# Score pairs interleaved with the projections of the next half batch; the queries' low part against the rows of high keys alone

### Which function is being tuned?

```python
def _L0_xattn_ref(xq, xkv, Wq, Wkv, Wout, bout):
    q = (xq @ Wq.T).reshape(B, SQ, NUM_HEADS, HEAD_DIM)
    kv = (xkv @ Wkv.T).reshape(B, SKV, 2, NUM_HEADS, HEAD_DIM)
    k, v = (kv[:, :, 0], kv[:, :, 1])
    att = jax.nn.softmax(jnp.einsum('bxhd,byhd->bhxy', q, k) * scale, axis=-1)
    x = jnp.einsum('bhxy,byhd->bxhd', att, v).reshape(B, SQ, H)
    return x @ Wout.T + bout
...
x = x + _L0_xattn_ref(_layernorm(x, axis=-1), ctx_1024, L0_xattn_Wq, L0_xattn_Wkv, L0_xattn_Wout, L0_xattn_bout)
```

### What was edited?

There are no stages in a batch any more. A step is half a batch's projections (the keys and values of 8 heads), cut into four periods, one for each chunk of 3, 3, 3 and 4 token tiles. In each period TensorE also takes one whole pair of heads of the half batch before, in the order of `PE_STEPS`. Transposed tiles, keys and values share three banks in rotation, each freed when its low part has been made; the transposed probabilities go back into the banks of their scores. Values are computed in 256 columns, two tiles to a bank; keys in 384 columns (450 at the end). Three tiles of each batch are loaded and transposed twice. The low part of the queries is multiplied with the 64 rows that hold high keys only, no longer with the low keys as well. These rows alternate between the upper and the lower half from chunk to chunk, and scores are issued for two banks at a time, high parts first. The query splits are made for each pair. `Wout` is loaded at the start of the mixer, not at the end of the attention; the reciprocals are stored in an order in which four neighbours are contiguous.

```diff
--- before.py
+++ after.py
-NTILE = len(TILES)
...
-SBANKS = 4
-ET_LAST = 512 - P
-SB = (SKV + 1 - ET_LAST) // (SBANKS - 1)
-S_AT = [(SBANKS - 1 - j) * SB for j in range(SBANKS)]
-SBN = [SKV - S_AT[0]] + [SB] * (SBANKS - 1)
+SBANKS = len(CHUNKS)
...
+SBN = [sum(TOKENS[i] for i in chunk) for chunk in CHUNKS]
...
-PE_STEPS = [("turn", 0, 0), ("mix", -1, 1), ("mix", -1, 2), ("scores", 1, 1), ("turn", 0, 1), ("scores", 1, 0), ("scores", 1, 2),
-            ("scores", 1, 3), ("turn", 0, 2), ("mix", -1, 3), ("turn", 0, 3), ("mix", 0, 0)]
-ACT_STEPS = [("high", -1, 2), ("products", -2, 0), ("exp", 0, 0), ("exp", 0, 1), ("high", 0, 0), ("high", -1, 3), ("exp", 0, 2),
...
+
+
+PERIODS = len(CHUNKS)
+STEPS = 2 * B + 1
+ALL_PAIRS = B * PAIRS
+CT_TILES = 10
+FIRST = len(CHUNKS[0])
...
+PE_STEPS = [("scores", 0), ("turn", 0), ("keys", 0), ("probs", 0), ("turn", 1), ("keys", 1), ("probs", 1), ("probs", 2), ("turn", 2),
+            ("values", 0), ("probs", 3), ("turn", 3), ("values", 1), ("mix", 0)]
+ACT_STEPS = [("products", 0), ("turn", 0), ("exp", 0), ("exp", 1), ("exp", 2), ("exp", 3), ("keys", 0), ("high", 0), ("turn", 1),
+             ("keys", 1), ("high", 1), ("high", 2), ("turn", 2), ("values", 0), ("high", 3), ("turn", 3), ("values", 1)]
+DVE_STEPS = [("max", 0), ("max", 1), ("max", 2), ("max", 3), ("turn", 0), ("keys", 0), ("low", 0), ("turn", 1), ("keys", 1),
+             ("low", 1), ("low", 2), ("turn", 2), ("values", 0), ("low", 3), ("turn", 3), ("values", 1)]
+
+
+def chunk_of(s, i):
+
+    return i if s % 2 == 0 else (i + 1) % PERIODS
...
         k2 = sb("k2", [P, PAIRS, SKVE], F32R)
...
-        e = sb("e", [P, 2, SKV])
-        e2 = sb("e2", [P, NTILE + 1, 2, 2, SQ], F32R)
...
-        qb_hi = sb("qb_hi", [P, PAIRS, P], F32R)
-        qb_lo = sb("qb_lo", [P, PAIRS, P], F32R)
...
+        qb_hi = sb("qb_hi", [P, 2, P], F32R)
+        qb_lo = sb("qb_lo", [P, 2, P], F32R)
...
+        av = sb("av", [P, 2, 2, SQ])
         o = sb("o", [P, 2, G, SQ])
         s_ps = ctx.enter_context(nc.psum_tensor("s_ps", [P, SBANKS, 512], F32))
...
-                    sp.dma_start(inv_dram[bass.ds(b, 1), h, :].rearrange("a (k x) -> x (a k)", x=SQ),
-                                 inv[h * SQ:(h + 1) * SQ, :], allow_slow_non_contiguous=True).then_inc(o_out, 16)
...
+                    sp.dma_start(inv_dram[b:b + 1, h, :, :, :].rearrange("a u x k -> x (a u) k"),
+                                 inv[h * SQ:(h + 1) * SQ, :].rearrange("x (u k) -> x u k", u=2)).then_inc(o_out, 16)
...
+            def bank_of(n):
+
+                if n >= BANKS:
+                    pe.wait_ge(low_done, n - BANKS + 1)
+                return proj[n % BANKS]
+
+            def turn(n):
+
+                b, i = TURNED[n]
+                tok = TOKENS[i]
+                pe.wait_ge(ctx_in[n % RING], 16 * (n // RING) + 16)
+                out = bank_of(before("turn", n))
                 for d in range(DC):
-                    mm = pe.transpose(t_bank(i)[:, d * P:d * P + n], ring[place][0:n, off // P, d * P:(d + 1) * P], ident[0:n, 0:n])
-                mm.then_inc(t_done, 1)
+                    mm = pe.transpose(out[:, d * P:d * P + tok], ring[n % RING][0:tok, d * P:(d + 1) * P], ident[0:tok, 0:tok])
+                mm.then_inc(filled, 1)
 
             def split3(out, w_hi, w_lo, m_hi, m_lo, first, last):
...
+            def keys(s, i, k):
+
+                c, at = chunk_of(s, i), place_of(s, i)
+                out = bank_of(before("keys", s, i, k))
+                pe.wait_ge(low_done, before("turn", last_turned(s, i)) + 1)
+                g = 2 * (s % 2) + k
+                for d in range(DC):
+                    w, m = (slice(None), d, slice(g * P, (g + 1) * P)), (slice(None), d, slice(at * P, at * P + width(c)))
+                    mm = split3(out[:, 0:width(c)], wkv_hi[w], wkv_lo[w], cT_hi[m], cT_lo[m], d == 0, d == DC - 1)
+                mm.then_inc(filled, 1)
+
+            def values(s, i, k):
+
+                c, at = chunk_of(s, i), place_of(s, i)
+                out = bank_of(before("values", s, i, k))
+                for x, t in enumerate(CHUNKS[c][2 * k:2 * k + 2]):
+                    n, col = TOKENS[t], (at + 2 * k + x) * P
                     for d in range(DC):
-                        w = (slice(None), d, slice(g * P, (g + 1) * P))
-                        m = (slice(None), c % 2, d, slice(0, n))
-                        mm = split3(s_ps[:, g, 0:n], wkv_hi[w], wkv_lo[w], cT_hi[m], cT_lo[m], d == 0, d == DC - 1)
-                mm.then_inc(k_done, 1)
...
-            def scores(b, p, j):
-                if p:
-                    pe.wait_ge(exp_done, b * PAIRS * SBANKS + (p - 1) * SBANKS + j + 1)
-                if p and j == 0:
-                    pe.wait_ge(e_lo_done[0], b * PAIRS + p)
-                n = SBN[j] + SBN[j] % 2
-                k = k2[:, p, S_AT[j]:S_AT[j] + n]
-                pe.matmul(s_ps[:, j, 0:n], qb_hi[:, p, :], k, start=True, stop=False)
-                pe.matmul(s_ps[:, j, 0:n], qb_lo[:, p, :], k, start=False, stop=True).then_inc(s_done, 1)
...
+            def scores(gp):
+
+                p = gp % PAIRS
+                pe.wait_ge(qb_done, 8 * gp + 8)
+                if p % PERIODS == 0:
+                    pe.wait_ge(low_done, before("keys", gp // PERIODS, PERIODS - 1, 1) + 1)
+                for two in ((0, 1), (2, 3)):
+                    for j in two:
+                        if gp:
+                            pe.wait_ge(e_lo_done, (gp - 1) * SBANKS + j + 1)
+                        n = width(j)
+                        pe.matmul(s_ps[:, j, 0:n], qb_hi[:, gp % 2, :], k2[:, p, S_AT[j]:S_AT[j] + n], start=True, stop=False)
+                    for j in two:
+                        n, rows = width(j), high_rows(p, j)
+                        pe.matmul(s_ps[:, j, 0:n], qb_lo[rows, gp % 2, :], k2[rows, p, S_AT[j]:S_AT[j] + n], start=False, stop=True).then_inc(s_done, 1)
+
+            def turn_probs(gp, u):
+
+                pe.wait_ge(exp_done, gp * SBANKS + u + 1)
+                for k, i in enumerate(CHUNKS[u]):
+                    n = TOKENS[i]
+                    mm = pe.transpose(s_ps[0:n, u, k * P:(k + 1) * P], e[:, i * P:i * P + n], ident[:, :])
+                mm.then_inc(et_done, 1)
+
+            def mix(gp):
+
+                p = gp % PAIRS
+                if gp:
+                    pe.wait_ge(av_read, gp)
+                if p % PERIODS == 0:
+                    pe.wait_ge(low_done, before("values", gp // PERIODS, PERIODS - 1, 1) + 1)
+                for u in range(SBANKS):
+                    pe.wait_ge(e_lo_done, gp * SBANKS + u + 1)
+                    for i in CHUNKS[u]:
+                        n = TOKENS[i]
+                        mm = pe.matmul(av_ps[:, 0:256], v2[0:n, i, 2 * p:2 * p + 2, :, :].rearrange("t h s d -> t (h s d)"),
+                                       e2[0:n, i, :, :, :].rearrange("t h s x -> t (h s x)"),
+                                       start=(i == CHUNKS[0][0]), stop=(i == CHUNKS[-1][-1]))
+                mm.then_inc(av_done, 1)
+
+            pe.wait_ge(zeroed, 4)
+            for n in range(FIRST):
+                turn(n)
+            for s in range(STEPS):
+                for i in range(PERIODS):
+                    turns, gp = list(turned_in(s, i)), PERIODS * (s - 1) + i
+                    for what, k in PE_STEPS:
+                        if what == "turn" and k < len(turns):
+                            turn(turns[k])
+                        elif what == "keys" and s < 2 * B:
+                            keys(s, i, k)
+                        elif what == "values" and s < 2 * B:
+                            values(s, i, k)
+                        elif what == "scores" and gp >= 0:
+                            scores(gp)
+                        elif what == "probs" and gp >= 0:
+                            turn_probs(gp, k)
+                        elif what == "mix" and gp >= 0:
+                            mix(gp)
+
+        def turned_out(n):
...
+        def keys_to(s, i, k, sub, part):
+
+            pair, c = 4 * (s % 2) + 2 * k + sub, chunk_of(s, i)
+            return k2[high_rows(pair, c) if part == 0 else high_rows(pair + 1, c), pair, tokens(c)]
...
```

More of the change, by code:

```diff
@@ new lines @@
+TURNED = [(0, t) for t in CHUNKS[0]]
+TURNED_IN, PLACES, LAST_TURNED = {}, [place_of(0, 0) + x for x in range(FIRST)], {(0, 0): FIRST - 1}
+for _s in range(STEPS):
+    for _i in range(PERIODS):
+        _to = turned_chunk(_s, _i)
+        TURNED_IN[_s, _i] = range(0)
+        if _to:
+            _tiles = CHUNKS[chunk_of(*_to)]
+            TURNED_IN[_s, _i] = range(len(TURNED), len(TURNED) + len(_tiles))
+            TURNED += [(_to[0] // 2, t) for t in _tiles]
+            PLACES += [place_of(*_to) + x for x in range(len(_tiles))]
+            LAST_TURNED[_to] = len(TURNED) - 1
+        if _s % 2 and _i < PERIODS - 1 and _s < 2 * B:
+            LAST_TURNED[_s, _i] = LAST_TURNED[_s - 1, _i + 1]
```

(214 more changed lines are left out.)

368 lines of the change are left out of this document (79 added, 289 removed).

### What does the profiler show before the change?

One profiled execution on the slowest core, in us unless ns is written; L12 is line 12 of the kernel. 1 busy time (PEld: TensorE's weight loads), 2 busy tenths in 40 slices (PEclk: granted clock), 3 DMA queues, 4 the chain that ended last, 5 costly groups with the idle time before them and its releaser, 6 DMA issues. The chain is left out here.

```text
span 2533.4 us, 37106 instructions
## 1 busy us (share of the span) xinstructions
PE 2313.5 (91%) x15164; PEld 2078.0 (82%) x15164; DVE 1279.1 (50%) x2319; ACT 1153.9 (46%) x2822; POOL 354.1 (14%) x457
## 2 busy tenths in 40 slices
PE   7999999999999999999999999999999774599995
PEld 6989888888888888888888889898989643399995
DVE  5464646465656555565656464646464647500002
ACT  2363736464646455555546464636363621011110
POOL 2002020101111020202020202020202047200001
PEclk9999999999999999999999999999999977699998
DMA  5102011110102020101020202020202061177773
GB/s 198 41 7 55 8 54 21 42 36 26 37 25 38 24 45 17 45 17 47 15 53 9 53 9 53 9 60 2 61 1 53 5 186 43 64 254 245 250 251 116
DMA packets 105593, 163.21 MB, mean 64 GB/s; under 512 B 24640, under 2 KB 35392, under 8 KB 105296
## 3 DMA queue, kind: packets, MB, share of 16 engines
q1 hardware_dynamic: 101328, 149.82, 19.6%
q0 software_dynamic: 4096, 11.02, 1.6%
HBM read 145.02 MB, written 15.79 MB: 63 GB/s over the span
## 5 line engine op out<-in xcount | busy, mean ns | idle before, releaser
L625 DVE TENSOR_TENSOR k<-s_ps,k 64x512 fp32r<-64x512 f32 (+1 forms) x384 | 273.3, 712 | 372.6 <-ACT k L551 366.5
L416 PE MATMUL s_ps<-cT_hi,wkv_hi 128*128 128x256 f32 (+1 forms) x1536 | 448.2, 292 | 10.0 <-DVE cT_lo L620 10.0
L417 PE MATMUL s_ps<-cT_lo,wkv_hi 128*128 128x256 f32 (+1 forms) x1536 | 441.0, 287 | 0.0
L418 PE MATMUL s_ps<-cT_hi,wkv_lo 128*128 128x256 f32 (+1 forms) x1536 | 440.2, 287 | 0.0
L551 ACT ACTIVATE k<-s_ps 64x512 fp32r<-64x512 f32 (+1 forms) x384 | 235.0, 612 | 408.3 <-PE s_ps L418 403.6
L416 PE MATMUL ve_ps<-wkv_hi,cT_hi 128*128 128x512 f32 (+1 forms) x832 | 336.2, 404 | 0.0
L417 PE MATMUL ve_ps<-wkv_lo,cT_hi 128*128 128x512 f32 (+1 forms) x832 | 327.8, 394 | 0.0
L418 PE MATMUL ve_ps<-wkv_hi,cT_lo 128*128 128x512 f32 (+1 forms) x832 | 327.3, 393 | 0.0
L556 ACT ACTIVATE e<-s_ps,neg_max 128x406 f32<-128x406 f32 (+1 forms) x512 | 299.7, 595 | 48.4 <-DVE neg_max L632 46.0
L652 DVE TENSOR_TENSOR v<-ve_ps,v 128x512 fp32r<-128x512 f32 (+1 forms) x208 | 143.8, 691 | 335.9 <-ACT v L588 335.9
L467 PE MATMUL av_ps<-e,v 128*128 128x256 f32 (+1 forms) x1664 | 283.0, 298 | 29.9 <-ACT q L568 29.9
(11 more groups left out here) (190 smaller groups left out, 3519.1 us busy)
## 6 DMA issues: line engine op xcount, KB each, us to landing
w<-in_L_ffn_W_dram SPq DMA_DIRECT2D x64, 1024.0 KB, 7.5
ring<-in_ctx_dram SPq DMA_DIRECT2D x96, 512.0 KB, 8.0
q<-q_dram POOLq DMA_DIRECT2D x64, 64.0 KB, 5.7
o_dram<-o SPq DMA_DIRECT2D x64, 64.0 KB
ob<-o_dram SPq DMA_DIRECT2D x16, 256.0 KB, 3.2
disp<-zeros SPq DMA_DIRECT2D x1, 2560.0 KB, 16.7
xin<-disp SPq DMA_DIRECT2D x8, 320.0 KB, 7.0
eout<-y POOLq DMA_DIRECT2D x8, 320.0 KB, 3.1
```

The costliest lines, as they stand in the source:

```text
L416: pe.matmul(out, w_hi, m_hi, start=first, stop=False)
L417: pe.matmul(out, w_hi, m_lo, start=False, stop=False)
L418: return pe.matmul(out, w_lo, m_hi, start=False, stop=last)
L625: dve.tensor_tensor(k_at(c, half, sub, 1), k_view(c, half, sub), k_at(c, half, sub, 0).bitcast(F32), ALU.subtract).then_inc(k_lo_done, 1)
```

### How long did it take before?

| what | value |
|---|---|
| time, median of 3 | 2535.92 us (2533.11 to 2538.22) |
| profiled execution | 2535.11 us, span 2533.4 us |
| TensorE busy | 2313.5 us, 91% of the span |
| its weight loads | 2078.0 us, 82% |
| VectorE busy | 1279.1 us, 50% |
| ScalarE busy | 1153.9 us, 46% |
| granted TensorE clock, mean | 0.974 |
| 300 to 1000 us: TensorE busy of 700 us | 671.30 us, clock 1.00 |
| 2063 to 2200 us: TensorE busy of 137 us | 87.68 us, clock 0.81 |

### What was expected?

TensorE's issue pace was taken to bound the attention. Filling 38 us, 124 pairs at 15.0 and four at 8 gave 1930 against 1963; with 15 from low parts and a few more, 53 less: 2483 us, range 2420 to 2550.

### Did it help?

The kernel now needs 0.66% less time.

The changed kernel takes 2518.76 us (median, 2515.53 to 2521.14) beside 2535.04 us of the kernel before on the same chip: a ratio of 0.9934, 95% interval [0.9917, 0.9951]. It is 0.66% faster, 16 us, where 53 us had been forecast. The profiled span went from 2533.4 to 2516.1 us.

What follows compares the result with a forecast made beforehand.

Steps and rivals of the forecast that it cites:

- TensorE is the bound: Attention: TensorE's issue pace bounds it; a 5.45 us score pair holds about 4.4 us of work, about 1 us idle.
- three more tiles: Context transposes: three more tiles turned per batch were counted at 1.1 us, beside 4.7 us for the existing ones.
- values in 256 columns: Value projections: computing them in 256 columns was to cost 37.1 us per batch, against 35.7 before.
- 15.0 us for a pair among projections: Attention's middle: 124 pairs at 15.0 us each, made of 14.2 us of work and 0.8 us of waiting.
- 0.8 of it waiting on the shared banks: Before the first value group: 1.3 us of waiting in five of eight pairs, 0.8 us per pair.
- The work was close: TensorE work in the interleaved attention: about 113.5 us per batch, 14.2 per pair.
- interleaving alone was forecast at 33 us: Whole attention: 1930 us with pairs among the projections against 1963 before, 33 less.
- a few more behind the attention: After the attention: later weight load and denser reciprocal store about cancel, a few us gained.
- the low parts on 64 rows as a gain of 15 us, at worst nothing: Scores: two low-part matmuls on different 64 rows may run side by side; 15 us counted of a possible 45.
- Until the first scores: Start of the attention: 38 us to fill before pairs run among projections.
- the four pairs without projections at the end: End of the attention: four pairs bare of projections at 8 us each.
- The forecast's strongest way to a slower kernel: Shared banks: ordered waits of 1.4 us per pair, low parts gaining nothing, 2575 us; slower had chance 0.18.

### Why was the prediction wrong in size?

**The outcome and its main cause.** The change made the kernel 0.66% faster, 16 us, by two effects of opposite sign. The new place of the pairs among the projections, with all that belongs to it, saves 65 us: with the queries' low part put back to what it was (all 128 rows, high and low of a bank next to each other) the kernel took 2468.75 us beside 2533.53 us of the kernel before, a ratio of 0.974. The new form of the low part costs 50 us of that (2518.76 against 2468.75). The forecast had 2483 us and a gain of 53.

**Right: TensorE is the bound, and its idle time around the pairs is what interleaving recovers.** Listed waits of a batch fell from 5.4 to 2.0 us, and the stretches in which stalls hide below the length of a matmul shrank too (mix from 15.4 to 12.2 us, transposes of probabilities from 11.6 to 10.3). Against that stand 2.4 us more for context transposes, where 1.1 had been counted for three more tiles and the other 1.2 are unlisted waiting, and 1.8 us more for values in 256 columns, where 1.4 had been counted. The parts of this (the order, the 256 columns, the tiles turned twice) were not measured each by itself.

**Too dark: 15.0 us for a pair among projections, 0.8 of it waiting on the shared banks.** With the low part put back a pair takes 14.7 us (117.6 for eight), 0.39 of it waiting before the values, listed or not. The place of the wait was right, the first value matmul behind VectorE's low part in five of eight pairs; its length was 0.6 to 0.7 us instead of 1.3. The work was close: 14.3 us for a pair against 14.2, a figure whose own terms add up to 114.0 us per batch and not to the 113.5 given. So interleaving alone was forecast at 33 us, with a few more behind the attention, and gave 65. That the changed kernel does take 15.1 us for a pair is luck: it is 14.7 and 0.4 for the low part.

**The step that failed: the low parts on 64 rows as a gain of 15 us, at worst nothing.** They do run side by side: both of a group start together, and a kernel in which both use the same 64 rows (in half of the banks these hold the low keys, so it computes something else with as many matmuls) loses 32 us against the changed one. What the sum lacked is the price of going between 128 and 64 rows. With half rows and one bank at a time, eight passages for a pair, the kernel took 2644.18 us, 1.39 us for each pair more than with full rows in that order, 0.17 us for each passage. The kernel with both low parts on the same rows has four passages and nothing side by side, and its scores take 0.68 us more than with full rows, again 0.17 us for each; its low-part matmuls are as many, so the cost goes with the passages. The changed kernel has four passages for each pair, 0.7 us, and two places where two matmuls share their time, 0.35 us. That is 0.35 us lost, and its timeline shows 0.33 (1.80 us for the scores instead of 1.47 in the mean), 42 us for 128 pairs.

The Trainium skill, "TensorEngine Tiling (Array Packing)", Key Properties, says that a change of tiling mode drains TensorE and that tiles work independently. The traces here agree with both: 0.17 us was lost in a passage, and 0.17 us gained by a pair of 384-column matmuls put side by side.

**Also missing: the order by banks delays the maxima.** VectorE starts on a bank when its low part is done. With full rows, two banks at a time cost 16 us (2484.81 against 2468.75) and four at a time 60 us (2528.58), though the eight matmuls last 1.47 us in all three; the pair's maximum is formed 2.60, 2.78 and 3.17 us after the scores' start. What grows in a batch is TensorE's waiting, and not its scores: with four banks at a time listed waits went from 1.9 to 3.4 us, the transposes of probabilities, which stand behind the exponentials, from 10.3 to 11.6, and keys from 36.0 to 36.9. That the delay reaches the keys and values through ScalarE's and VectorE's order of work on the shared banks fits the releasers in the profile, but no run separates it. It also undid the attempt to have fewer passages: with half rows and four banks at a time the scores took only 1.41 us of TensorE, and the kernel 2554.20 us. So the 50 us are not one cost but about 16 for the order and 34 for the half rows (2518.76 against 2484.81), which lose less than the 42 of their matmuls alone.

**Smaller terms.** Until the first scores it took 47.0 us instead of 38, and the four pairs without projections at the end 37.2 us (1966.15 to about 2003.4) instead of 32: 14 us together. The stretch behind the attention became 4 us shorter, where a few had been forecast, but this is not shown to be the change's doing: with the same instructions there, the seven kernels with the new attention took 512.5 to 517.2 us for it, the kernel before 517.0. What all seven share is that the output projection begins 18.3 to 18.8 us behind the last products and not 21.4: the mixer's first load follows the last store of reciprocals after about 3 us instead of 10.8, and the first transposes now wait for `Wout`.

**The other side.** The forecast's strongest way to a slower kernel, 1.4 us for a pair of waiting on shared banks, did not occur; it was 0.4. A slower kernel was near all the same, by a mechanism that was not named: the same change with four banks at a time is 0.8% slower than before.

### What carries over to other kernels?

Matmuls on 64 rows that run side by side pay only if several of them stand between two passages between row modes: count the passages, at 0.17 us each here, before you count the columns saved. With two between passages TensorE lost 0.33 us for a pair, with four it gained 0.06 (1.41 us for the scores instead of 1.47). When matmuls are reordered into groups, look at which engine waits for the first of them; here 0.2 us of delay at the head of a chain through VectorE and ScalarE cost 16 us in 128 turns although TensorE did the same work. Look for stalls in the times from start to start: a third or more of the wait ahead of the values stood in no list. A change of two parts is best measured with each part alone; here a gain of 65 us and a loss of 50 looked like one small gain.

### What was not expected of the hardware?

- A passage between 128 and 64 rows costs about 0.17 us, at a granted clock of 1.00 in the middle stretches. With a passage between all neighbours it was 0.37 us from a 384-column matmul to the next instead of 0.17 to 0.18. The cost lies on both sides of a passage: with the low parts on the same 64 rows, two 128-row matmuls ahead of one took 0.44 us (509.65 to 510.09) instead of 0.35, and the two 64-row matmuls between two passages 0.55 us (510.09 to 510.64).
- Two 64-row matmuls on different halves, into different banks, started in the same hundredth of a microsecond, and the group of two lasted 0.44 us; on the same half it lasted 0.62.
- 65 rows are no such case: the 13 matmuls of the mix, one of them with 65 rows, take 1.52 us in the changed kernel (from 909.86 to 911.38), 0.117 us each, as they do with full rows (12.2 us per batch in both).
- With half rows and one bank at a time, where each follows a passage, a 64-row matmul is listed with 439 ns; a 128-row one of the same columns, without passages, with 337 ns. It is the passage and not the 64 rows: with both low parts on the same 64 rows, the first behind the passage is listed with 0.44 us and the second with 0.34, and a 128-row matmul right behind a passage has 0.44 as well. Whoever waits for such a matmul starts later too: the first maximum starts 0.47 us after the start of its low part with half rows and 0.37 with full rows (508.04 to 508.41). From 300 to 1300 us, by form (mean ns behind the comma):

```profile
L496 PE MATMUL s_ps<-k,qb_lo 64*128 64x384 f32 x186 | 81.6, 439 | 0.0
...
L494 PE MATMUL s_ps<-k,qb_lo 128*128 128x384 f32 x204 | 68.8, 337 | 0.0
```
